# Delta stage of a transformer-like tower: where three tiles' inverses are turned, refilled and solved on VectorE

## The chip, the cores and the metric

One Trainium2 chip, 8 cores. Every core runs the same program on its own batch element (512 tokens by 256 channels), and no core talks to another. The metric is the device time in microseconds of the slowest core.

## What is computed

The tower is five layers, each added to its input: token attention, a gated delta net with a small feed-forward, a mixture of experts, a long convolution and a low-rank feed-forward. The change is in the second. Its reference, cut to what matters (8 heads, DK = DV = 128, 512 steps):

```python
def step(Sst, inp):                      # one token, one head: q, k, v, alpha, beta
    q_t, k_t, v_t, a_t, b_t = inp
    Sst = Sst * a_t[..., None, None]
    kv = jnp.einsum('bhd,bhde->bhe', k_t, Sst)
    delta = (v_t - kv) * b_t[..., None]
    Sst = Sst + jnp.einsum('bhd,bhe->bhde', k_t, delta)
    o_t = jnp.einsum('bhd,bhde->bhe', q_t, Sst) * scale
    return (Sst, o_t)
...
gate = (h @ Wg).reshape(b, s, H, DV)
o = rms_norm(o) * o_norm_w * jax.nn.silu(gate)
x = x + o.reshape(b, s, H * DV) @ Wo
m = ln_scale * rms_norm(x)
y = jnp.square(jax.nn.relu(m @ W_fc)) @ W_proj
return x + y
```

## The kernel before, in words

The 512 steps are taken in NT = 4 tiles of 128 tokens. Within a tile the recurrence is a triangular system, so that each tile needs, for each of its 8 heads, the inverse of a unit lower triangular 128x128 matrix. The kernel gets it in levels: the four 32x32 blocks on the diagonal first, by elimination on VectorE, then 64x64 and 128x128 from those by small products on TensorE.

One tile t goes through these steps (delta_stage, engine in brackets):

- keys_turned, key_products (TensorE), decayed_products (VectorE, L1659, four multiplications): the tile's matrix, in mps.
- fetch_blocks (SP): four transfers write the diagonal blocks to HBM (L1270), four read them back as mblk (L1276), laid out so that the elimination of all heads runs at once. It waits for decayed_products(t).
- start_rows (VectorE, L1677): yrow is filled with its first values. There is one yrow, so it waits until the tile before has left it (rows_out).
- solve_rows(t, first, end) (VectorE): the elimination, 31 steps of a multiplication (L1686) and a subtraction (L1687), each waiting for the one before. It can be cut anywhere into parts. The last step signals rows_done.
- place_rows (SP): four transfers carry yrow to HBM (L1283), and when they have landed four more carry the rows into the diagonal of Y (L1291), which signals rows_in. SP does its work in a written order: fetch_blocks(0), fetch_blocks(1), place_rows(0), fetch_blocks(2), three weights (wo, wfc, wproj), place_rows(1), fetch_blocks(3), place_rows(2), place_rows(3), experts' weights.
- turn_blocks (VectorE, L1699, three transposes): the blocks of Y, turned, into T64. It waits for rows_in, and for the tile before to have used T64. It signals turned.
- level_a32, level_b32, level_a64, level_b64 (TensorE products, copied back by ScalarE): the first of them (L1948) waits for turned.
- scaled_values (VectorE, L1706), from_state (TensorE, L1991 and L1998), residues (VectorE, L1714), deltas (TensorE, L2012), state_steps (L2021), from_deltas (L2032), next_state (VectorE, L1725 or L1729), outputs (L1738 or L1742), output_sums (L1749, L1750), the root on GpSimd (L1321), gated (L1758), outputs_turned, output_products (TensorE, L2049), middle (VectorE, L1764 on), hidden (TensorE, L2064), squared_hidden (VectorE, L1778), down (L2075) and row (L1785): the tile's result and its feed-forward.

The order on each engine is written out by hand, one list of calls for each engine, and an engine takes its instructions strictly in this order; a wait in front of one of them holds all that are behind it. TensorE takes, for t = 1 to 3: from_state(t), outputs_turned(t-1), deltas(t), output_products(t-1), state_steps(t), from_deltas(t), the value projection of tile t+1 in two halves with middle_turned(t-1) between, level_a32(t+1), hidden(t-1), level_b32(t+1), down(t-1), level_a64(t+1), the gate projection, level_b64(t+1). VectorE's list is the one that the diff touches:

Of the kernel before, what the change touches and what calls it, by code (L numbers as in the profile page):

```python
# [77 lines left out]
def bcast(ap, shape):  # L78

    while len(ap.shape) < len(shape):  # L80
        ap = ap.unsqueeze(len(ap.shape))
    return ap.broadcast_to(shape)
# [970 lines left out]
def delta_stage(nc, w, ident, minus_half, resid, residual_norm, used, room, qkvg, wq_rooms, projections, experts,  # L1053
# [15 lines left out]
    with ExitStack() as ctx:  # L1069
# [155 lines left out]
        def of_tri(use):  # L1225
            return tri[:, place[use], :], tb[place[use]]
# [7 lines left out]
        def diagonal(p):  # L1234
            return slice(N32 * p, N32 * (p + 1))
# [361 lines left out]
        def _(dve):  # L1597
            def after(ins):
                vec(dve, ins)
# [45 lines left out]
            def scale_keys(t):  # L1645
                dve.wait_ge(k_root, t + 1)
                if t >= KEPT:
                    for k in range(G):
                        stb[k].wait_full(dve, ("S", t - KEPT, k))
                dve.tensor_tensor(Kn[:, t % KEPT, :, :], Sk[t], bcast(rk[:, t, :], [P, GH, DK]), ALU.mult)\  # L1650
                   .then_inc(k_done, 1)

            def decayed_products(t):
                for k in range(G):
                    of_tri(("decay", t, k))[1].wait_emptied(dve, ("decay", t, k))
                for i in range(4):
                    bank, h = of_tri(("mp", t, i))
                    h.wait_full(dve, ("mp", t, i))
                    ins = dve.tensor_tensor(mps[t % KEPT][:, 2 * i:2 * i + 2, :, :],  # L1659
                                            bank.rearrange("p (h a e) -> p h a e", h=2, a=2),  # L1660
                                            E[:, 2 * i:2 * i + 2, :].unsqueeze(2).broadcast_to([P, 2, 2, P]),
                                            ALU.mult)
                    ins.then_inc(h.free, 1)
                h.wait_emptied(dve, ("mp", t, 3))
                dve.sem_inc(mp_done, 1)
# [6 lines left out]
            def start_rows(t):  # L1672
                if t > 0:
                    dve.wait_ge(rows_out, t * 4 * 16)
                else:
                    dve.wait_ge(masks_in, 2 * 16)
                inv(dve, dve.tensor_copy(yrow[:, :, :], yinit[:, :, :]))  # L1677
                dve.wait_ge(blocks_in[t % 2], (t // 2 + 1) * 4 * 16)

            def solve_rows(t, first, end):  # L1680

                for j in range(first, end):
                    n, r = N32 - 1 - j, j // 4 + 1
                    known = yrow[:, 0:r, j].unsqueeze(2).broadcast_to([P, r, n])
                    coupling = mblk[:, t % 2, j, j + 1:].unsqueeze(1).broadcast_to([P, r, n])
                    inv(dve, dve.tensor_tensor(ytmp[:, 0:r, 0:n], known, coupling, ALU.mult))  # L1686
                    inv(dve, dve.tensor_tensor(yrow[:, 0:r, j + 1:], yrow[:, 0:r, j + 1:], ytmp[:, 0:r, 0:n],  # L1687
                                               ALU.subtract))
                if end == N32 - 1:
                    dve.sem_inc(rows_done, 1)  # L1690

            def turn_blocks(t):
                dve.wait_ge(rows_in, (t + 1) * 4 * 16)
                if t > 0:
                    of_tri(("a64", t - 1))[1].wait_full(dve, ("a64", t - 1))
                else:
                    dve.wait_ge(zeros_done, 1)
                for p, at in ((0, 0), (1, 1), (2, 0)):
                    ins = dve.transpose(T64[diagonal(p), :, diagonal(at)], Y[diagonal(p), t % 2, :, diagonal(p)])  # L1699
                ins.then_inc(turned, 1)  # L1700

            def scaled_values(t):
                dve.wait_ge(root_b_done, 1)
                for f in range(2):
                    fb[f].wait_emptied(dve, ("proj", V_, t, f))
                dve.tensor_tensor(Vs, Vs, bcast(root_b[:, t, :], [P, GH, DK]), ALU.mult).then_inc(vp_done, 1)  # L1706

            def residues(t):
                dve.wait_ge(vp_done, t + 1)
                for k in range(G):  # L1710
                    stb[k].wait_full(dve, ("ks", t, k))
                    for h in range(HG):
                        at = HG * k + h
                        ins = dve.scalar_tensor_tensor(out=R[:, at, :], in0=stateb[:, k, h * P:(h + 1) * P],  # L1714
                                                       scalar=minus_eg[:, t, at:at + 1], in1=Vs[:, at, :],
                                                       op0=ALU.mult, op1=ALU.add)
                    ins.then_inc(stb[k].free, 1)
                stb[G - 1].wait_emptied(dve, ("ks", t, G - 1))
                dve.sem_inc(r_done, 1)
# [13 lines left out]
            def outputs(t):  # L1733
                for k in range(G):
                    bank, h = of_tri(("PW", t, k))
                    h.wait_full(dve, ("PW", t, k))
                    if t == 0:
                        ins = dve.tensor_copy(heads(O, k), split(bank))  # L1738
                    else:
                        _, from_state = of_tri(("qS", t, k))  # L1740
                        from_state.wait_emptied(dve, ("qS", t, k))
                        ins = dve.tensor_tensor(heads(O, k), heads(O, k), split(bank), ALU.add)  # L1742
                    ins.then_inc(h.free, 1)
                h.wait_emptied(dve, ("PW", t, G - 1))
                dve.sem_inc(o_done, 1)

            def output_sums(t):
                dve.wait_ge(squares_o, t + 1)
                after(dve.tensor_reduce(osum[:, :], sq[:, :, :], AXX, ALU.add))  # L1749
                dve.scalar_tensor_tensor(out=osum[:, :], in0=osum[:, :], scalar=1.0 / DK, in1=qterm[:, t, :],  # L1750
                                         op0=ALU.mult, op1=ALU.add).then_inc(reduced_o, 1)

            def gated(t):
                dve.wait_ge(o_root, t + 1)
                for f in range(2):
                    fb[f].wait_emptied(dve, ("proj", G_, t, f))
                for h in range(GH):
                    ins = dve.scalar_tensor_tensor(out=O[:, h, :], in0=O[:, h, :], scalar=ro[:, h:h + 1],  # L1758
                                                   in1=Gs[:, h, :], op0=ALU.mult, op1=ALU.mult)
                ins.then_inc(og_done, 1)  # L1760
# [14 lines left out]
            def squared_hidden(t):  # L1775
                for k in range(2):
                    dve.wait_ge(hid_relu, 2 * t + k + 1)
                    dve.tensor_tensor(heads(hT, k), split(front[:, k, :]), heads(hid, k), ALU.mult)\  # L1778
                       .then_inc(fb[k].free, 1)
                    fb[k].wait_emptied(dve, ("hid", t, k))  # L1780
                    dve.sem_inc(hT_done, 1)
# [14 lines left out]
            LAST_ROW = N32 - 1  # L1796
# [38 lines left out]
            reduce_square(Q_, 3)  # L1835
            start_rows(1)
            decayed_products(2)
            solve_rows(1, 0, 3)
            turn_blocks(0)
            scaled_values(0)  # L1840
            solve_rows(1, 3, LAST_ROW)

            next_state(0)
            outputs(0)
            scale_keys(3)
            output_sums(0)
            start_rows(2)
            solve_rows(2, 0, 4)
            scaled_values(1)
            gated(0)  # L1850
            turn_blocks(1)
            solve_rows(2, 4, 22)
            decayed_products(3)

            for t in range(1, NT):
                residues(t)
                if t == 1:
                    solve_rows(2, 22, LAST_ROW)
                if t == 2:
                    solve_rows(3, 18, LAST_ROW)  # L1860
                middle(t - 1)
                if t < last:
                    next_state(t)
                outputs(t)
                output_sums(t)
                if t < last:
                    turn_blocks(t + 1)
                if t == 1:
                    start_rows(3)
                    solve_rows(3, 0, 4)  # L1870
                squared_hidden(t - 1)
                gated(t)
                if t < last:
                    scaled_values(t + 1)
                row(t - 1)
                if t == 1:
                    solve_rows(3, 4, 18)
# [1148 lines left out]
```

## Time and profile before

| | us |
|---|---|
| median of 3 runs | 549.29 (546.85 to 568.28) |
| profiled execution | 550.03 |
| its span, core 5, the slowest | 548.2 |
| spans of the 8 cores | 534.6 to 548.2 |
| TensorE busy | 462.4 (84%) |
| VectorE busy | 311.0 (57%) |
| ScalarE busy | 278.4 (51%) |

The difference between the profiled execution's time and its span, 1.8 us, lies around the program. All times of events below are in us from the start of that core's span. A row of a timeline gives start and length in us, engine, line, operation, tiles and count, and in brackets how long the engine stood idle before it and for whom it waited. Rows of the same kind that follow each other are merged, so that a count of 4 covers four instructions and a length runs from the first start to the last end.

### The profile page before, as it was taken

How to read it: one execution, taken by the hardware profiler on the slowest of the kernel's cores; microseconds unless marked ns; L12 is line 12 of the kernel's file. 1: busy time of each engine (PE TensorE's matmuls, PEld its weight loads, DVE VectorE, ACT ScalarE, POOL GpSimd, SP SyncE). 2: the span in 40 equal slices, each digit the busy share in tenths (PEclk: the TensorE clock that was granted, in tenths of full speed). 3: DMA queues.
4: the chain of work that ended last, by engine and by line, in shares of the span. 5: the costliest groups of instructions: out<-in, count | busy, mean ns of one | idle time of the engine just before them, and what ended most of it. 6: DMA issues, size and time to landing. Idle time of an engine off the chain costs nothing. (4 is left out here: it accounts for less than half of the span.)

```text
span 548.2 us, 7916 instructions; the slowest of 8 cores (534.6 to 548.2 us)
## 1 busy us (share of the span) xinstructions
PE 462.4 (84%) x2890; PEld 348.3 (64%) x2890; DVE 311.0 (57%) x750; ACT 278.4 (51%) x491; POOL 213.6 (39%) x157
## 2 busy tenths in 40 slices
PE   6846738899699795949989799879999999998977
PEld 4412213337577574737968688767788888896742
DVE  0773615336466789787768733644945555456511
ACT  1488587651746993555444334227555455441042
POOL 6299999970206101010010100276985553103400
PEclk8855957859579997898999989999999999998978
DMA  5476230100070122710300102006386131000001
GB/s 131 164 181 110 53 156 2 43 0 1 18 206 5 45 49 53 246 20 2 64 6 1 20 1 106 0 9 222 93 261 238 31 77 34 1 2 1 1 1 38
DMA packets 38477, 36.89 MB, mean 67 GB/s; under 512 B 22691, under 2 KB 29454, under 8 KB 38438
## 3 DMA queue, kind: packets, MB, share of 16 engines
q1 hardware_dynamic: 38070, 35.79, 23.1%
q10 hardware_dynamic: 368, 0.59, 0.4%
q8 instruction: 23, 0.38, 0.3%
q14 instruction: 16, 0.13, 0.1%
HBM read 30.67 MB, written 5.28 MB: 66 GB/s over the span
## 5 line engine op out<-in xcount | busy, mean ns | idle before, releaser
L810 DVE TENSOR_REDUCE maxima<-scores 128x2 f32<-128x1024 f32 x32 | 38.1, 1220 | 36.8 <-PE scores L864 36.8
L1321 POOL TENSOR_TENSOR ro<-osum,minus_half 128x8 f32<-128x8 f32 x4 | 6.5, 1636 | 129.5 <-DVE osum L1750 129.5
L739 ACT ACTIVATE probs<-scoresT 128x512 f32<-128x512 f32 x64 | 34.7, 595 | 16.5 <-PE scoresT L889 13.1
L889 PE MATMUL scoresT<-qstack,kstack 64*128 64x512 f32 x64 | 26.6, 640 | 19.0 <-ACT probs L739 14.3
L2437 DVE SCALAR_TENSOR_TENSOR pre<-m_ups,b,up 128x512 f32<-128x512 f32 (+1 forms) x27 | 20.1, 745 | 39.5 <-ACT up L2345 39.1
L2345 ACT ACTIVATE up<-m_ups,b 128x512 f32<-128x512 f32 (+1 forms) x27 | 18.5, 685 | 44.4 <-PE m_ups L2517 44.4
L889 PEld LDWEIGHTS scoresT<-qstack,kstack 64*128 64x128 f32 x64 | 12.4, 253 | 33.4 <-ACT probs L739 26.4
L1350 ACT ACTIVATE qkvg<-g_front 128x512 f32<-128x512 f32 x32 | 18.6, 598 | 25.0 <-PE g_front L1899 24.9
L864 PE MATMUL scores<-kstack,qstack 64*128 64x512 f32 x64 | 20.5, 635 | 11.3 <-DVE maxima L810 5.5
L1686 DVE TENSOR_TENSOR ytmp<-yrow,mblk 128x60 f32<-128x60 f32 (+24 forms) x124 | 26.3, 212 | 5.0 <-DMA mblk<-g_blocks 0.3
L1687 DVE TENSOR_TENSOR yrow<-yrow,ytmp 128x60 f32<-128x60 f32 (+24 forms) x124 | 26.2, 211 | 4.3
L899 PE MATMUL heads<-probs,vones 128*32 128x256 f32 x256 | 28.1, 527 | 0.0
L1317 POOL TENSOR_TENSOR rk<-norm,minus_half 128x8 f32<-128x8 f32 x4 | 6.6, 1639 | 53.1 <-DVE norm L1639 53.1
L2424 DVE TENSOR_TENSOR m_hT_lo<-pre,m_hT_hi 128x512 fp32r<-128x512 f32 (+1 forms) x27 | 23.1, 856 | 7.3 <-ACT pre L2331 7.3
L2511 PE MATMUL m_ups<-m_XT_hi,vg_hi 128*128 128x512 f32 (+1 forms) x60 | 24.1, 402 | 1.5 <-DVE pre L2437 0.8
L864 PEld LDWEIGHTS scores<-kstack,qstack 64*128 64x128 f32 x64 | 7.8, 240 | 26.7 <-DVE maxima L810 15.1
L2511 PE MATMUL m_ups<-m_XT_hi,vg_lo 128*128 128x512 f32 (+1 forms) x60 | 23.6, 393 | 0.0
L2285 POOL TENSOR_TENSOR m_rest_lo<-w,m_rest_hi 128x512 fp32r<-128x512 f32 (+1 forms) x12 | 12.9, 1095 | 23.8 <-ACT m_rest_hi L2339 23.8
L1025 POOL TENSOR_TENSOR vg_lo<-qkvg,vg_hi 128x352 fp32r<-128x352 f32 x20 | 20.7, 1063 | 0.4
L2495 PE MATMUL m_outs<-m_rest_hi,m_hT_hi 128*128 128x256 f32 (+1 forms) x72 | 20.5, 284 | 0.0
L2495 PE MATMUL m_outs<-m_rest_hi,m_hT_lo 128*128 128x256 f32 (+1 forms) x72 | 20.3, 282 | 0.0
L2495 PE MATMUL m_outs<-m_rest_lo,m_hT_hi 128*128 128x256 f32 (+1 forms) x72 | 20.1, 280 | 0.0
(404 smaller groups left out, 1341.8 us busy)
## 6 DMA issues: line engine op xcount, KB each, us to landing
qkvg<-in_w SPq DMA_DIRECT2D x9, 704.0 KB, 6.5
w<-in_w2a SPq DMA_DIRECT2D x9, 256.0 KB
staged<-qk_hi SPq DMA_DIRECT2D x8, 256.0 KB, 5.5
mblk<-g_blocks SPq DMA_DIRECT2D x16, 128.0 KB, 2.7
inv<-in_inv SPq DMA_DIRECT2D x1, 2048.0 KB, 13.3
staged<-qk_lo SPq DMA_DIRECT2D x4, 256.0 KB, 5.5
room<-in_Wk SPq DMA_DIRECT2D x1, 1024.0 KB, 7.1
room<-in_Wq SPq DMA_DIRECT2D x1, 1024.0 KB, 9.1
```

Source lines behind the costliest of these rows:

```text
L739: act.activation(probs[:, n % RING, i, :], scoresT[:, i % 2, :], ACT.Exp, scale=0.25)\
L810: dve.tensor_reduce(maxima[:, t, 2 * p:2 * p + 2], scores[:, 2 * (u % 2):2 * (u % 2) + 2, :], AXX, ALU.max).then_inc(score_free, 1)
L864: mm = pe.matmul(scores[:, 2 * (u % 2) + j, :], qstack[rows, p, t * P:(t + 1) * P], kstack[rows, p, :], start=True, stop=True)
L889: pe.matmul(scoresT[:, i % 2, :], kstack[rows, p, t * P:(t + 1) * P], qstack[rows, p, :], start=True, stop=True).then_inc(scoreT_full, 1)
L899: mm = pe.matmul(heads[32 * i:32 * i + 32, g % 2, cols], vones[:, t, 4 * g + i, :], probs[:, n % RING, i, cols], start=(t == 0 and half == ...
L1025: ins = pool.tensor_tensor(self.lo[e % self.RING][:, i, c, :], self.whole[e % 2][:, i, c, :], self.hi[e % self.RING][:, i, c, :].bitcast(F ...
L1686: inv(dve, dve.tensor_tensor(ytmp[:, 0:r, 0:n], known, coupling, ALU.mult))
L1687: inv(dve, dve.tensor_tensor(yrow[:, 0:r, j + 1:], yrow[:, 0:r, j + 1:], ytmp[:, 0:r, 0:n], ALU.subtract))
L2424: dve.tensor_tensor(hT_lo[0:s, e % 2, m, :], pre[0:s, k, :], hT_hi[0:s, e % 2, m, :].bitcast(F32), ALU.subtract).then_inc(hid_done, 1)
L2437: dve.scalar_tensor_tensor(out=pre[0:s, k, :], in0=ups[0:s, k, 1, :], scalar=b13[0:s, e, 1, m:m + 1], in1=up[0:s, k, :], op0=ALU.add, op1= ...
L2495: mm = pe.matmul(outs[:, k, j // 2, (j % 2) * D:(j % 2 + 1) * D], a[0:rows, k, m, j * P:(j + 1) * P], b[0:rows, m, :], start=(m == 0 and i ...
L2511: pe.matmul(ups[0:s, k, i, :], a[e % weights.RING][:, i, c, cols], XT_hi[:, c, :], start=(c == 0 and a is weights.hi), stop=False)
```

## The change

In VectorE's list: the blocks of tile 0 are turned ahead of all steps of tile 1's elimination instead of behind its first three. yrow is refilled for tile 2, and tile 1's blocks are turned, ahead of the sums of tile 0's output; before, the sums, four steps of tile 2, the scaling of the values and the gating of tile 0 stood ahead of the turn. Tile 2's 31 steps are cut as 0 to 4, 4 to 16 and 16 to 31 instead of 0 to 4, 4 to 22 and 22 to 31, the last part behind residues(1). In the loop, turn_blocks(t+1) stands ahead of output_sums(t). No instruction is added or taken away, and no other engine's list is touched.

```diff
             start_rows(1)
             decayed_products(2)
-            solve_rows(1, 0, 3)
             turn_blocks(0)
             scaled_values(0)
-            solve_rows(1, 3, LAST_ROW)
+            solve_rows(1, 0, LAST_ROW)
 
             next_state(0)
             outputs(0)
             scale_keys(3)
+            start_rows(2)
+            turn_blocks(1)
+            scaled_values(1)
             output_sums(0)
-            start_rows(2)
             solve_rows(2, 0, 4)
-            scaled_values(1)
             gated(0)
-            turn_blocks(1)
-            solve_rows(2, 4, 22)
+            solve_rows(2, 4, 16)
             decayed_products(3)
 
             for t in range(1, NT):
                 residues(t)
                 if t == 1:
-                    solve_rows(2, 22, LAST_ROW)
+                    solve_rows(2, 16, LAST_ROW)
                 if t == 2:
                     solve_rows(3, 18, LAST_ROW)
                 middle(t - 1)
                 if t < last:
                     next_state(t)
                 outputs(t)
-                output_sums(t)
                 if t < last:
                     turn_blocks(t + 1)
+                output_sums(t)
                 if t == 1:
                     start_rows(3)
                     solve_rows(3, 0, 4)
```

## Rows read from the trace of the kernel before

**Rows 1.** The page's first line.
```profile
span 548.2 us, 7916 instructions; the slowest of 8 cores (534.6 to 548.2 us)
```
**Rows 2.** Waits, 205 to 345 us: who waited for whom, us, times, longest.
```profile
PE g_tri L1948 <- DVE T L1699: 17.2, 4, 7.5
...
DVE hT L1778 <- ACT Ue L1503: 8.5, 4, 4.6
```
**Rows 3.** Timeline of TensorE: start, length, line, operation [idle before].
```profile
246.97 1.07 PE L1948 MATMUL g_tri<-T,room 32*32 32x32 f32 x32 [7.51 <-DVE T L1699]
...
260.51 1.95 PE L1991 MATMUL g_state<-St,KQ 128*128 128x128 f32 x16
...
264.95 1.95 PE L2012 MATMUL g_state<-RU,Y 128*128 128x128 f32 x16
...
279.74 0.69 PE L1948 MATMUL g_tri<-T,room 32*32 32x32 f32 x32 [1.76 <-DVE T L1699]
280.36 3.84 PE L2064 MATMUL g_front<-MT,wfc 128*128 128x128 f32 x32
...
314.71 0.69 PE L1948 MATMUL g_tri<-T,room 32*32 32x32 f32 x32 [2.36 <-DVE T L1699]
```
**Rows 4.** Timeline of VectorE, tile 0's turn to tile 3's.
```profile
211.54 2.48 DVE L1659 TENSOR_TENSOR room<-g_tri,E 128x512 f32<-128x512 f32 x4
...
215.52 1.33 DVE L1699 STREAM_TRANSPOSE T<-Y 32x256 f32<-32x256 f32 x3
...
218.46 0.22 DVE L1686 TENSOR_TENSOR ytmp<-yrow,mblk 128x54 f32<-128x54 f32 x1
...
231.72 0.18 DVE L1687 TENSOR_TENSOR yrow<-yrow,ytmp 128x8 f32<-128x8 f32 x1
...
238.90 1.22 DVE L1749 TENSOR_REDUCE osum<-sq 128x8 f32<-128x1024 f32 x1 [0.79 <-ACT sq L1491]
...
240.23 0.29 DVE L1677 COPY yrow<-yinit 128x256 f32<-128x256 f32 x1
...
246.94 0.21 DVE L1686 TENSOR_TENSOR ytmp<-yrow,mblk 128x54 f32<-128x54 f32 x1
...
261.67 2.16 DVE L1714 SCALAR_TENSOR_TENSOR RU<-g_state,minus_eg,qkvg 128x128 f32<-128x128 f32 x8 [0.27 <-PE g_state L1991]
...
270.39 0.42 DVE L1764 TENSOR_TENSOR X<-g_front,norm_x 128x256 f32<-128x256 f32 x1 [2.32 <-PE g_front L2049]
...
278.36 1.33 DVE L1699 STREAM_TRANSPOSE T<-Y 32x256 f32<-32x256 f32 x3
...
313.32 1.33 DVE L1699 STREAM_TRANSPOSE T<-Y 32x256 f32<-32x256 f32 x3
```
**Rows 5.** Issues into Y, all four (first, last line); tile 1's, tile 2's last, with landing.
```profile
235.87 3.24 SPq L1291 DMA_DIRECT2D Y<-g_rows  x4
...
L1291 SPq DMA_DIRECT2D Y<-g_rows x1: 450/450/450, 238.7 to 238.7; - x1
...
DMA to landing us min/median/max: 1.8/1.8/1.8
...
L1291 SPq DMA_DIRECT2D Y<-g_rows x1: 448/448/448, 273.4 to 273.4; - x1
...
DMA to landing us min/median/max: 2.2/2.2/2.2
...
310.03 1.78 SPq L1291 DMA_DIRECT2D Y<-g_rows  x4
```
**Rows 6.** Timeline of GpSimd: tile 0's output root.
```profile
240.40 1.64 POOL L1321 TENSOR_TENSOR ro<-osum,minus_half 128x8 f32<-128x8 f32 x1 [28.84 <-DVE osum L1750]
```
**Rows 7.** TensorE by stretch: length, busy, granted clock, DMA share, GB/s.
```profile
316.00:317.00 1.00, 1.00 (x7) 0.50 0.00 0
```
**Rows 8.** Timeline of TensorE on core 7, tile 0's hidden products.
```profile
272.15 5.46 PE L2064 MATMUL g_front<-MT,wfc 128*128 128x128 f32 x32
```
**Rows 9.** DMA issues, 215 to 245 us: count, size, us to landing.
```profile
wproj<-in_Wproj SPq DMA_DIRECT2D x1, 1024.0 KB, 11.2
```

## The prediction

> **What bounds the kernel now.** The page comes first: one execution of 548.2 us on core 5 [rows 1], which with the 1.8 us around it is the 550.0 us of the profiled run. The change is in the delta stage, so the second view is the chain of waits between 205 and 345 us. There TensorE stands still 17.2 us in four stops, at most 7.5 each, and always for the same thing: the first product of a tile's inverse (L1948), which waits for VectorE's turned blocks T (L1699) [rows 2]. The third view is TensorE's timeline: stops of 7.51 us ahead of tile 1's product at 246.97, 1.76 ahead of tile 2's at 279.74, 2.36 ahead of tile 3's at 314.71 [rows 3]. So the stage ends when the turned blocks let it, and the question is what sets the start of turn_blocks: VectorE's own order, or the DMA trip of the rows through HBM. The fourth and fifth views, VectorE's timeline [rows 4] and the transfers into Y [rows 5], answer it. For tile 1 the last of the four transfers starts at 238.7 and lands 1.8 us later, at 240.5, but the turn starts at about 245.6 (its three transposes end just ahead of the 246.94 row). Order decides: 5.1 us. For tile 2 the last lands at 273.4 + 2.2 = 275.6 and the turn starts at 278.36: order again, 2.8 us. For tile 3 the issues end at 310.03 + 1.78 = 311.8, the last of them started some 0.4 before, and with 1.8 to 2.2 it lands between 313.2 and 313.6; the turn starts at 313.32: there the trip decides.
>
> **Tile 0's turn, ahead of three solving steps.** decayed_products(2) ends at 211.54 + 2.48 = 214.02; the turn starts at 215.52 and would start up to 1.35 us sooner [rows 4]. This brings TensorE's tile-0 chain forward by 0 to 1.35 us. VectorE's own work up to the last step of tile 1's rows (231.72 + 0.18 = 231.90) is the same, only reordered, and the rows' trip starts there. The next thing that counts is that landing at 240.5, so I take 0. The cover is the trip of 8.6 us; were it gone, the gain would be 1.35.
>
> **Tile 1's turn, ahead of sums and steps.** Nothing is removed, it is all order. Keys are scaled by 238.1 (0.79 ahead of the 238.90 row), refilling yrow takes 0.3 (0.29 at 240.23), then VectorE stands in front of the rows from 238.4 to 240.5: a new wait of 2.1 us (up to 3.4 with tile 0's gain). Behind it in the queue are the values' scaling, the sums, all solving and gated(0); TensorE waits for none of these but the turn. The first product then starts at 240.5 + 1.4 = 241.9 and not at 246.97, 5.1 sooner.
> What VectorE then does up to tile 2's last row: sums, four steps, scaling, gating and the turn, 246.94 - 238.90 = 8.0, less the refilling of 0.3 that is already done; the 27 other steps, which for tile 1 ran from 218.46 to 231.90, 13.4; one decayed_products 2.48 + 0.15 = 2.6; residues 2.16 + 0.14 = 2.3. Together 26.1 (rounding each term at the end), so rows_done(2) comes at 266.6 instead of 270.39 - 2.32 = 268.1. Three waits could break this. The output root on GpSimd takes 1.64 [rows 6], four steps of 13.4/27 = 0.5 each lie beside it. The residues want TensorE's state product, which started 13.5 behind tile 1's first product (260.51 - 246.97) [rows 3]: 255.4, first half full near 256.4; VectorE arrives about 266.6 - 2.3 - 15 x 0.5 = 256.8. Both fit, by less than half a microsecond. And decayed_products(3) is read by SP's block fetch, which now goes out some 4.5 us sooner and is through before place_rows(2) is due.
> TensorE then reaches deltas(1) at 255.4 + (264.95 - 260.51) = 259.9, 5 us sooner. The 2.32 us that VectorE waits for the output projection at 270.39 go, as that product is 5 us sooner and VectorE 1.5.
>
> **Tile 2's inverse in four parts, and its turn before output_sums(1).** The parts 0 to 4, 4 to 16, 16 to 31 cost the same 31 steps; nine steps become fifteen behind residues(1), where TensorE has 5 us of work of its own. Now the turn is bound by the trip: from the last row to the landing it took 275.6 - 268.1 = 7.5. VectorE is free by 266.6 + 0.2 + (278.36 - 270.39) - 1.3 (the sums, now behind) = 273.5, the landing is at 274.1. So the turn goes from 278.36 to 274.1: 4.2 sooner. The four issues can stall, as in tile 1, where they took 3.24 us and not the 1.78 of tile 3 [rows 5]; tile 1's stall is already in my 240.5, so one in tile 2 would cost 1.4 and the lack of one in tile 1 would give 1.4. I take them as even, take off 0.2 for small gaps, and keep 4.0 (ends 2.6 and 5.4).
>
> **The clock.** TensorE's idle time ahead of tile 2's first product grows: its work before that ended at 279.74 - 1.76 = 278.0, which is 13.0 behind deltas(1); now 259.9 + 13.0 = 272.9, and the product starts at 275.5. That is 2.6 us and not 1.76. Behind the 2.36 us ahead of tile 3 the granted clock stands at 0.50, which is 1.2 GHz, in the stretch 316 to 317 [rows 7], and on core 7 it fell behind tile 2's shorter stop too: the hidden products took 5.46 us there against 3.84 here [rows 3, 8]. VectorE's squarings wait for exactly that (8.5 us in four waits, [rows 2]), so 1.6 us are paid. I expect the fall: 4.0 - 1.6 = 2.4. The ends are no fall (4.0), and a fall on the cost side of both a DMA stall and the clock (1.0).
> The Trainium skill, page "TensorE: Matmul & The Clock Gate", section "HAM oscillation — how this bites in real kernels", says that waits for data between groups of products let the clock be halved again and that the next group then starts cold. By it the sum is 2.4; by this core's own row at tile 2, where 1.76 us of idle time did nothing, 4.0.
>
> **Tile 3's turn before output_sums(2).** The landing decides before and after: gain 0. The sums come 1.4 us later (the turn's length, 240.5 to 241.9), under the longest of the squarings' waits, 4.6 us [rows 2]. Cost 0, and 1.4 if that cover were gone. All behind it, experts' weights included, hangs on this stage's end and moves with it.
>
> **Sum.** 0 + 4.0 - 1.6 + 0 = 2.4 us sooner: the profiled run's 550.0 becomes 547.6, and the median of the runs shown, 549.3, which I count from, becomes 546.9. A measurement of this kernel tells about 2% (11 us) from no change; this is 0.4%.
>
> **Rivals.**
> A second outcome: the clock holds behind tile 2's stop. For it: on this core it held there at 1.76 us. Against: the 2.36 us stop ahead of tile 3. Time 549.3 - 4.0 = 545.3.
> Third, the reordering does nothing measurable, because a core's end is set by tile 3's rows and VectorE reaches them no sooner. Against: VectorE has no idle time of another cause between tile 2's turn and tile 3's last row but the squarings, which move with the turn. Time 549.3.
> Fourth, slower: the new wait in VectorE's queue is paid in full. If the waits that should go (for tile 3's products and for the output projection) stay, rows_done(2) comes at 268.1 + 2.1 = 270.2, the turn at 277.7, only 0.7 sooner, and the clock's 1.6 makes it 0.9 slower: 550.2. It decides as soon as less than 1.0 us of VectorE's later idle time goes. Against it: those waits hang on TensorE's chain, which the turn itself brings forward by 5 us.
> The Trainium skill, page "DMA: Bandwidth & Descriptors", in its practical table on overlapping DMA with compute, advises to issue early and wait on the semaphore late; the change waits early, so by that rule the time is the fourth case's 550.2. At tile 3, where the turn sits on its landing already, this trace shows no cost of it.
> Fifth, slower by more: a row transfer lands late. The longest landing under load is 11.2 us, for a weight of the output part [rows 9], against 2.0: 9.2 more on one trip gives 5.2 slower, 554.5; it decides from 4 us of extra landing. Against: that weight was issued at about 220 and is in before the rows leave at 232.
>
> **Chances.** Forecast 0.45, clock holds 0.27, no change 0.13, wait paid 0.11, late landing 0.04. The likeliest is 546.9. The range must hold the first four cases, with the runs' own spread of some 2 us: 543.3 to 551.3. Faster by over 2% (below 538.3) 0.01, within 0.97, slower (above 560.3) 0.02, since no case reaches either bound and only an unseen one could.
>
> **What would show it.** TensorE's stop ahead of tile 1's first product at 2 to 3 us instead of 7.5, and ahead of tile 2's at 2.5 to 3.5; each turn of tiles 1 and 2 directly behind the landing of its rows, with VectorE idle in front of it; no wait left for the output projection at tile 1; the granted clock at 0.5 in the hidden products behind tile 2's turn; the span from tile 1's last row to tile 2's turn at 42.2 instead of 46.5 us. The prediction is wrong if VectorE waits over 1 us for tile 3's products or the state products ahead of residues(1), or if tile 3's turn is not earlier by what tile 2's hidden part is.

## The result, and the profile after

The changed kernel takes 545.71 us (median of 20 runs) beside 549.35 us of the kernel before (median of 20); the ratio is 0.9936 with a 95% interval of 0.9912 to 0.9960, which is 3.5 us faster (2.2 to 4.8). I had forecast 2.4. A second comparison (e9 below) gave 0.9915 (0.9892 to 0.9938).

The page's first line and two rows of the waits, 205 to 345 us, of the changed kernel on core 5; they answer to [rows 1] and [rows 2]:

```profile
span 545.5 us, 7916 instructions; the slowest of 8 cores (527.8 to 545.5 us)
```
```profile
PE g_tri L1947 <- DVE T L1699: 11.7, 4, 3.3
...
DVE T L1699 <- DMA Y<-g_rows: 7.6, 3, 2.7
```

In sum, TensorE's four stops ahead of a tile's first product fell from 17.2 to 11.7 us, the longest from 7.5 to 3.3. And there is a kind of wait that the trace of before did not have: VectorE itself now stands 7.6 us in front of its turns, for the rows' landing. TensorE's timeline on core 5, for [rows 3] (the changed kernel is one line shorter, so that L1947 here is L1948 there):

```profile
243.12 0.69 PE L1947 MATMUL g_tri<-T,room 32*32 32x32 f32 x32 [2.87 <-DVE T L1699]
...
277.00 0.69 PE L1947 MATMUL g_tri<-T,room 32*32 32x32 f32 x32 [3.13 <-DVE T L1699]
277.62 5.47 PE L2063 MATMUL g_front<-MT,wfc 128*128 128x128 f32 x32
```

Tile 1's stop went from 7.51 to 2.87 us, tile 2's from 1.76 up to 3.13 (tile 3's is 2.41 for 2.36), and the hidden products behind it take 5.47 us for 3.84. The granted clock of a stretch within them shows why (length, busy, clock, DMA share, GB/s): TensorE is busy all the time and has half of its clock, 1.2 GHz.

```profile
279.00:280.00 1.00, 1.00 (x7) 0.50 0.00 0
```

VectorE's timeline on core 5, for [rows 4]:

```profile
241.73 1.33 DVE L1699 STREAM_TRANSPOSE T<-Y 32x256 f32<-32x256 f32 x3 [2.62 <-DMA Y<-g_rows]
...
255.76 2.48 DVE L1659 TENSOR_TENSOR room<-g_tri,E 128x512 f32<-128x512 f32 x4
...
268.15 0.42 DVE L1764 TENSOR_TENSOR X<-g_front,norm_x 128x256 f32<-128x256 f32 x1
...
275.61 1.33 DVE L1699 STREAM_TRANSPOSE T<-Y 32x256 f32<-32x256 f32 x3 [2.32 <-DMA Y<-g_rows]
...
312.25 1.33 DVE L1699 STREAM_TRANSPOSE T<-Y 32x256 f32<-32x256 f32 x3 [2.66 <-DMA Y<-g_rows]
```

The turns of tiles 1, 2 and 3 wait for the transfer, and the wait for the output projection at L1764 is gone. So is one that the kernel before had at L1659, where tile 3's matrix waited for TensorE's products:

```profile
258.21 1.46 DVE L1659 TENSOR_TENSOR room<-g_tri,E 128x512 f32<-128x512 f32 x2 [1.97 <-PE g_tri L1938]
```

The transfers of the rows, out of yrow and into Y, on core 5 of the changed kernel, for [rows 5]:

```profile
234.19 2.48 SPq L1283 DMA_DIRECT2D g_rows<-yrow  x4
238.07 1.98 SPq L1291 DMA_DIRECT2D Y<-g_rows  x4
...
272.16 1.80 SPq L1291 DMA_DIRECT2D Y<-g_rows  x4
```

**A ruler for all runs.** The first transfer out of yrow (L1283) marks a tile's last row, r; the first transpose (L1699) marks its turn, T; the last row update of the stage (L1785) ends it. The table gives the distances between these starts (for the end, its end) in us, worked out from the timelines of all eight cores of one profiled execution, as their mean. The ratios leave out executions in which the clock of a whole die was lowered, and the table leaves out cores that had such a clock all through the stage, two in the run of e4 and two in that of e7.

```
kernel               r0>r1  r1>T1  T1>r2  r2>T2  T2>r3  r3>T3  T3>end  r0>end
before               25.83  13.83  22.77  10.19  27.34   7.83  51.90   159.69
changed              26.24   8.16  26.38   8.50  28.81   7.81  51.49   157.38
e1_turn0             26.07  12.45  22.51  10.19  28.16   7.87  51.34   158.59
e2_cut22             25.99   8.05  26.35   7.56  27.35   7.86  51.48   154.66
e3_sums_first        25.92   8.05  26.41   7.99  28.80   7.90  51.29   156.36
e4_warm2 (6 cores)   26.36   8.01  26.50   8.02  28.68   7.88  51.82   157.25
e5_turn1_alone       25.82   8.39  26.35   9.50  27.74   7.87  51.07   156.73
e6_warm2_half        26.21   8.04  26.44   8.35  27.54   8.10  51.83   156.53
e7 (6 cores)         25.86   8.38  26.35   7.52  27.59   7.82  52.21   155.73
e8                   25.82   7.57  26.35   7.47  27.38   7.77  50.67   153.03
e9 (changed again)   25.98   8.50  26.43   8.14  28.69   7.72  51.28   156.74
e10 (e8 again)       25.87   7.73  26.35   8.14  27.25   8.13  50.88   154.35
```

How it reads: from before to changed, tile 1's turn comes 5.7 us sooner, 3.6 of it is taken back up to tile 2's last row, tile 2's turn gives 1.7 more, and then 1.5 is lost between tile 2's turn and tile 3's rows. The 3.6 is a difference of two things. On core 5 the sums, four steps, scaling and gating, some 6.2 us of work that stood ahead of the turn, now stand behind it; and 2.4 us of waits for TensorE that VectorE had behind the turn (1.97 in the row of L1659 above) are gone, since TensorE got its turned blocks sooner. The stage is 2.3 us shorter. One core's trip varies by a microsecond or more, and the two profiles of the same changed kernel differ by 0.6 in the total (157.38 and 156.74), so differences of the total below that say nothing; the columns T1>r2 and T2>r3 vary least.

### The profile page after: what moved, and what is told of

Its sections match the earlier page's. It is cut to its first block and busy times, and to the rows that moved or that the text cites. A ratio compares the mean times of both kernels' runs of the same rounds, so it can differ in the third digit from the quotient of the medians.

```text
span 545.5 us, 7916 instructions; the slowest of 8 cores (527.8 to 545.5 us)
## 1 busy us (share of the span) xinstructions
PE 470.6 (86%) x2890; PEld 353.0 (65%) x2890; DVE 311.0 (57%) x750; ACT 278.2 (51%) x491; POOL 213.5 (39%) x157
## 5 line engine op out<-in xcount | busy, mean ns | idle before, releaser
L899 PE MATMUL heads<-probs,vones 128*32 128x256 f32 x256 | 29.4, 555 | 0.0
```

The costliest lines, as they stand in the source:

```text
L899: mm = pe.matmul(heads[32 * i:32 * i + 32, g % 2, cols], vones[:, t, 4 * g + i, :], probs[:, n % RING, i, cols], start=(t == 0 and half == ...
```

## The experiments

Theory: the turns of tiles 1 and 2 are bound by VectorE's order before and by the rows' trip after, the steps of tile 2 cost the same wherever they are cut, and the clock takes back 1.5 us. Rivals: the new cut, the swap in the loop or tile 0's turn carries the gain; the slower hidden products are not on the path.

### e1: tile 0's turn alone

```diff
 # on the kernel before
-            solve_rows(1, 0, 3)
             turn_blocks(0)
             scaled_values(0)
-            solve_rows(1, 3, LAST_ROW)
+            solve_rows(1, 0, LAST_ROW)
```

> The kernel before, with tile 0's turn alone moved ahead of tile 1's first three steps. Theory (everything hangs on tile 1's row trip, and tile 1's turn still stands behind sums, steps and gating here): no gain; where the landing of tile 0's rows is late, VectorE waits in front of the turn, so that tile 0's last row to tile 1's last row takes 25.8 us as before on the cores where it has landed and up to 1 us more on the others; TensorE's stop ahead of tile 0's first product shrinks by about 1 us. Time -0.5 to +1 us against before. Rival (the earlier turn brings all of TensorE forward and is part of the gain): 1 to 1.4 us faster, with tile 1's turn to tile 2's turn shorter.

The rival was right in the size, and my theory wrong for this kernel: the stage is 1.1 us shorter. It comes by r1>T1, which falls from 13.83 to 12.45, and not where the rival had it, between the turns of tiles 1 and 2 (32.7 us for 33.0). VectorE's timeline on core 2 shows where it comes from, first of this run, then, on core 5, of the kernel before:

```profile
219.99 1.51 DVE L1725 COPY St<-g_state 128x512 f32<-128x512 f32 x2
```
```profile
233.26 0.69 DVE L1725 COPY St<-g_state 128x512 f32<-128x512 f32 x1 [1.36 <-PE g_state L2021]
```

The state of tile 0 is there when VectorE asks; before, it waited for it. As long as tile 1's turn stands behind the sums and gating, VectorE's own queue is the way to it, and this wait was on that way. Two of the eight cores paid a part of it back in r0>r1, by waiting for tile 0's rows. The clock fell on more cores at tile 2 than before and on fewer at tile 3, which adds 0.8 us to T2>r3 and takes 0.6 off T3>end; the two nearly cancel. This run and e2, e3, e4, e6 and e7 have no ratio and are read from the table alone.

### e2: the cut at 22 again

```diff
 # on the changed kernel
-            solve_rows(2, 4, 16)
+            solve_rows(2, 4, 22)
...
-                    solve_rows(2, 16, LAST_ROW)
+                    solve_rows(2, 22, LAST_ROW)
```

> The changed kernel with tile 2's steps cut at 22 again and not at 16, so that six steps (3.1 us) stand ahead of decayed_products(3) and residues(1) instead of behind. Theory of the prediction (all of VectorE's steps lie on the way from tile 1's rows to tile 2's, wherever they are cut; residues(1) 3 us later only eats TensorE's slack): tile 1's last row to tile 2's turn stays at 43.0 us (mean of the cores) or grows by up to 1, and, since TensorE's work before the turn ends 3 us later, its stop ahead of tile 2's first product shrinks from 3.1 to 5.0 us to 1 to 2 us and the clock holds: tile 2's turn to tile 3's back from 36.6 to 35.1. Time 0.5 to 1.5 us faster than the changed kernel. Rival (the new cut is what brings the gain, since it frees TensorE's deltas earlier): tile 1's last row to tile 2's turn grows by 2 to 3 us and most of the gain over before is gone.

The mechanism of the theory held, and the rival fell. T1>r2 is 26.4 us with either cut, to a tenth: where the steps are cut does not matter to tile 2's last row. T2>r3 falls from 28.81 to 27.35, since the clock holds on all eight cores. Three numbers missed: TensorE's stop shrank further than to 1 to 2 us, and from tile 1's last row to tile 2's turn it took 42.0 us and not 43.0 or more, as the trip of tile 2's rows was 0.9 shorter; and with it the stage is 2.7 us shorter than in the changed kernel's first profile and 2.1 shorter than in its second, more than the 0.5 to 1.5 that I gave. Whether the shorter trip belongs to the cut is not shown: e7 and e8, with the same cut, have it too, and e10 does not. TensorE on core 5, then VectorE on the same core:

```profile
274.61 0.69 PE L1947 MATMUL g_tri<-T,room 32*32 32x32 f32 x32
275.23 3.84 PE L2063 MATMUL g_front<-MT,wfc 128*128 128x128 f32 x32
```
```profile
267.11 0.42 DVE L1764 TENSOR_TENSOR X<-g_front,norm_x 128x256 f32<-128x256 f32 x1 [1.43 <-PE g_front L2048]
...
273.08 1.33 DVE L1699 STREAM_TRANSPOSE T<-Y 32x256 f32<-32x256 f32 x3 [0.82 <-DMA Y<-g_rows]
```

TensorE has no stop left ahead of the product (0.7 us on core 0), since its deltas come 3 us later and its work runs up to the turn or past it. VectorE has a wait of 1.43 us for the output projection again, and it costs nothing, since the landing at 273.08 still decides.

### e3: sums ahead of the turn in the loop

```diff
 # on the changed kernel
+                output_sums(t)
                 if t < last:
                     turn_blocks(t + 1)
-                output_sums(t)
```

> The changed kernel with output_sums(t) ahead of turn_blocks(t+1) again inside the loop. Theory (the landing of tile 2's rows comes 2.3 to 4.2 us after VectorE has finished outputs(1), and the sums with their wait for ScalarE take 2.8): on cores where the wait is longest nothing is lost, on the others up to 0.6 us; mean 0 to 0.4 us slower than the changed kernel; at tile 3 nothing. Rival (this swap is a part of the gain of its own): 1.4 us slower at each of the two turns, 2 to 3 us in all.

The rival falls: nothing near 2 us is lost, and the stage is no longer than the changed kernel's. Beyond that the run can't tell. r2>T2 came out at 7.99 us against 8.50 and 8.14 in the two profiles of the changed kernel, the other way than expected and inside what the landings vary by. On five cores it stands at 7.73 or 7.74 us, with no wait in front of the turn: that is VectorE's own way through outputs and sums. With the turn first it goes down to 7.1 where the landing is early (7.08 to 8.27 in e2). So the swap is worth some 0.6 us at the most, on some cores.

### e4 and e6: 22, then 12 idle products ahead of tile 2's first product

The idle products multiply the identity with itself, and nothing reads what they give.

```diff
 # on the changed kernel; e6 has 12
             def level_a32(t):
-                pe.wait_ge(turned, t + 1)
                 out, hand = of_tri(("a32", t))
                 hand.wait_free(pe, ("a32", t))
+                for i in range({2: 22}.get(t, 0)):
+                    pe.matmul(out[:, 0:P], ident[:, :], ident[:, :], start=True, stop=True)
+                pe.wait_ge(turned, t + 1)
```

> The changed kernel with 22 products of the identity with itself (128x128, about 2.5 us together), into the bank of the coming product, ahead of TensorE's wait for tile 2's turn; they compute nothing that is used. Theory (TensorE's stop of 3.1 to 5.0 us ahead of tile 2's first product lets the granted clock fall, and the hidden products behind it are on the path): hidden products of tile 0 back from 5.4 to 3.84 us on most cores, tile 2's turn to tile 3's from 36.6 to 35.1 us, time 1 to 1.6 us faster than the changed kernel. Rival (the slow stretch is hidden by VectorE's steps, or idle time isn't what lowers the clock): the hidden products or the distance of the turns stay, time unchanged.

It came out between the two: the hidden products are back at 3.84 us on all six cores of the table, and T2>r3 stays at 28.68. TensorE's timeline on core 3 shows that I had the size of the filling wrong by a factor of two, as each product stands in the trace as two passes (x44):

```profile
260.33 5.07 PE L1945 MATMUL g_tri<-ident 128*128 128x128 f32 x44
265.33 0.69 PE L1949 MATMUL g_tri<-T,room 32*32 32x32 f32 x32
265.96 3.84 PE L2065 MATMUL g_front<-MT,wfc 128*128 128x128 f32 x32
```

5.07 us is longer than the stop. On this core the turn had ended at 262.24 + 1.33 = 263.57, and the product starts 1.8 us later. The clock was won and about the same time given back. So e6 repeats it with 12:

> The changed kernel with 12 instead of 22 idle products ahead of the wait for tile 2's turn. In the run with 22 each one took two passes of 0.11 us, 5.1 us together and longer than the stop, so that they themselves held the first product back. With 12 they take 2.8 us, less than the shortest stop of 3.1. Theory (the clock's fall costs the 1.5 us between tile 2's turn and tile 3's last row): that distance falls from 28.8 to 27.2 to 27.6 us on the cores whose stop is about 3 us, and stays near 28.8 on cores where 2 us of stop are left and the clock falls all the same; mean 27.4 to 28.0. Rival (the clock isn't the cause, as 22 products kept it and the distance stayed at 28.8): 28.8 on all cores.

T2>r3 falls to 27.12 to 27.15 on six cores and stays at 28.77 and 28.74 on cores 6 and 7. Core 0, then core 6, where the 24 passes take 2.84 us as well and end at 269.60:

```profile
272.45 2.84 PE L1945 MATMUL g_tri<-ident 128*128 128x128 f32 x24
275.61 0.69 PE L1949 MATMUL g_tri<-T,room 32*32 32x32 f32 x32 [0.32 <-DVE T L1699]
276.24 3.84 PE L2065 MATMUL g_front<-MT,wfc 128*128 128x128 f32 x32
```
```profile
271.93 0.69 PE L1949 MATMUL g_tri<-T,room 32*32 32x32 f32 x32 [2.33 <-DVE T L1699]
272.56 5.46 PE L2065 MATMUL g_front<-MT,wfc 128*128 128x128 f32 x32
```

Where 0.32 us of the stop are left the clock holds, where 2.33 are left (a late landing) it falls; over all cores it holds with up to 1.29 us left and falls with 1.77 (core 7) and 2.33. Nothing but idle time was replaced, so this shows both that filling the stop keeps the clock and that the 1.6 us are on the path.

### e5: tile 1's turn alone

```diff
 # on the kernel before
             scale_keys(3)
-            output_sums(0)
             start_rows(2)
-            solve_rows(2, 0, 4)
+            turn_blocks(1)
             scaled_values(1)
+            output_sums(0)
+            solve_rows(2, 0, 4)
             gated(0)
-            turn_blocks(1)
             solve_rows(2, 4, 22)
```

> The kernel before with one part of the change alone: yrow's refilling, tile 1's turn and the scaling ahead of output_sums(0). Tile 0's turn, the cut at 22 and the order in the loop are those of before. Theory (tile 1's turn is the part that gains, and the later cut lets TensorE stand still too long): tile 1's last row to its turn 8.1 us (13.8 before), from there to tile 2's last row 26.4, from there to tile 2's turn 8.5 to 9.2, because the turn waits behind the sums, and from there to tile 3's last row 27.2 with the clock held. Tile 0's last row to the end of the stage 155 to 156 us, that is 1.5 to 2.5 us better than the changed kernel's 157.4 and 4 to 5 better than the 159.7 of before. Rival (the parts need each other): 157 or more.

This one part makes the stage 3.0 us shorter than before (156.73 for 159.69), which is all that the whole change gives (157.38, and 156.74 in its second profile). The ratio is 0.9924 with a wide interval, 0.9845 to 1.0002, so that the times alone would not show it. r1>T1 is 8.39, T1>r2 26.35, as said. It missed at two places, and so the total of 155 to 156: r2>T2 is 9.50, above the 8.5 to 9.2 that I gave, and T2>r3 27.74 and not 27.2, since the clock fell on three of the eight cores though the stop was 1.76 us on all.

### e7, e8 and the pair e9, e10: a better version

e7 is e2 with tile 0's turn behind three steps again. e8 adds 9 idle products ahead of tile 3's first product, with the wait for the turn behind them as in e4.

```diff
 # on the changed kernel
+            solve_rows(1, 0, 3)
             turn_blocks(0)
             scaled_values(0)
-            solve_rows(1, 0, LAST_ROW)
+            solve_rows(1, 3, LAST_ROW)
...                                              # cut at 22 as in e2; in level_a32, e8 alone:
+                for i in range({3: 9}.get(t, 0)):
+                    pe.matmul(out[:, 0:P], ident[:, :], ident[:, :], start=True, stop=True)
```

> The changed kernel with the cut at 22 and with tile 0's turn behind three steps again, as before. Theory (with tile 1's turn on its landing, tile 0's earlier turn gives nothing and now and then waits): tile 0's last row to tile 1's last row 25.8 us on every core instead of 25.9 to 27.2, tile 1's last row to its turn unchanged at 8.1, though TensorE's state product of tile 0 comes a microsecond later; tile 0's last row to the stage's end 0 to 0.3 us under that of the cut at 22 alone, 154.7. Rival (tile 0's turn is worth 1.1 us, as it was alone): 155.8.

r0>r1 is 25.8 us on all six cores but one, where yrow could be refilled only 0.3 us later, as its old rows left late, and tile 1's turn still waits for its landing on each of them. The total came out at 155.73, the number of the rival, but by other columns: of the 1.1 us over e2, 0.7 is T3>end, where the clock fell on five of the six cores. So this run alone decides nothing; in e8 and e10, with the same order, r1>T1 is 7.57 and 7.73, the lowest of all, with VectorE waiting for the landing (0.3 to 2.2 us), so that tile 0's earlier turn brings nothing once tile 1's turn is early.

> The kernel of e7 with 9 idle products (2 passes of 0.11 us each, 2.0 us together) ahead of TensorE's wait for tile 3's turn, where it stands 2.2 to 2.6 us in every kernel so far and the clock falls on about half of the cores. Theory (idle time ahead of a product lowers the clock): the hidden products of tile 1 take 3.84 us on all cores, tile 3's turn to the stage's end 50.7 us on all cores instead of 50.7 or 52.3, mean 0.8 us less than in e7. Rival (the fall is set by something else there): 52.3 on half of the cores still, or the products hold back the first product and it is 51 or more everywhere.

The clock holds at tile 3 as well: all eight cores have T3>end at 50.66 to 50.70 us, 1.5 less in the mean than in e7 (I had said 0.8, for a clock that falls on half of the cores; in e7 it fell on five of six). The stage takes 153.0. The ratio to before is 0.9884 (0.9831 to 0.9937).

> The changed kernel, unaltered, on the same chip and beside the same runs of the kernel before as e10. Theory: tile 0's last row to the stage's end 157 to 158 us as in its first profile, 0.5% faster than before (ratio 0.992 to 0.997). Rival (the first profile's cores were a lucky or unlucky draw of landings and clock): the stage off by over 1.5 us.

> The kernel of e8 unaltered (changed kernel, tile 2 cut at 22, tile 0's turn behind three steps, 9 idle products ahead of tile 3's first product). Theory (the late cut and the idle products keep the clock at both stops, tile 1's early turn brings the rest): 153 us from tile 0's last row to the stage's end, ratio to before 0.985 to 0.992, 3.5 to 5 us under the changed kernel of e9. Rival (e8's eight undisturbed cores were a lucky draw of the clock): hidden products of tile 1 at 5.4 us on some cores, 154 to 155 us.

Beside the same runs of before (549.19 us), the changed kernel has 545.38 us and a ratio of 0.9915 (0.9892 to 0.9938), a little under the 0.992 to 0.997 that I gave, as its stage of 156.74 is a little under the 157 to 158. e10 has 541.03 us and 0.9852 (0.9829 to 0.9875): 1.5% under the kernel before and, by the two ratios, 3.5 us under the changed one, with intervals that do not touch. On core 7 of e10 the idle products (18 passes, 2.17 us) end 0.24 us before tile 3's first product starts.

The stage came out at 154.35, inside the rival's 154 to 155, but only in part for its reason. The clock fell at tile 3 on one core: on core 1 the turn came 9.05 us after the last row, 1.57 us of the stop outlasted the filling, and T3>end was 52.32. Core 0 had the same with 1.91 us left, and there the clock held. Most of the 1.3 us over e8 are longer trips at tiles 2 and 3 (8.14 for 7.47, 8.13 for 7.77).

## Why the prediction held, and where its steps did not

- **What bounds the kernel** held: order for tiles 1 and 2, the trip for tile 3. After the change each of these turns sits on its landing, and r3>T3 did not move (7.83, 7.81). One sign that I had named for a wrong prediction, a wait of VectorE over 1 us for tile 3's products or ahead of residues(1), stayed away: on all cores of both profiles of the changed kernel it is at most 0.3 us.
- **Tile 0's turn, "so I take 0"**, missed twice, and its two errors have opposite signs. The earlier wait costs 0.4 us in the mean (r0>r1 from 25.83 to 26.24), as the rows of tile 0 have not landed on some cores: on core 7, with the longest r0>r1 (27.15), VectorE stood 0.95 us in front of this turn, and 0.58 ahead of refilling yrow. I had priced the gain and not the wait. And alone (e1) it is worth about 1.1 us, a gain that tile 1's early turn covers in the whole change. The cover that I named, the trip, is the right one.
- **Tile 1's turn**: 5.1 forecast, 5.7 measured in the mean. VectorE's work up to tile 2's last row: 26.1 forecast, 26.4 measured, the same within 0.3 us on nearly every core of every run with that order. None of the three waits that could have broken it came. TensorE's stop ahead of tile 1's first product is 2.8 to 3.6 us over the cores, for 2 to 3 forecast.
- **Tile 2's turn**: the trip was mis-sized. I took 7.5 us from one core's rows; the mean is 8.50 (7.52 on that core). The trace of before could have warned me: from tile 2's last row to its landing it has 7.4 us on core 5, the shortest of the eight, and 7.9 in the mean. "I take them as even" was half right: tile 1's trip is 8.16 in the mean where I had 8.6. Together both turns gave 3.8 us for the 4.0 forecast, and this nearness is in part luck: 0.6 us more at tile 1 and 1.0 less at tile 2. I also left a wait of 1.48 us for ScalarE in VectorE's way to this turn, though it belongs to the sums, which move behind; VectorE stood 2.3 to 4.2 us in front of the landing and not 0.6.
- **"The parts cost the same 31 steps"** is right for VectorE and wrong for the whole. I priced the new cut at nothing and the clock as something that comes with the early turn. e2 shows that the cut is what opens TensorE's stop: at 22, with the turns as early, the stop is gone on seven cores, 0.7 us on the eighth, and the clock holds on all.
- **The clock** fell as forecast, on eight cores of eight (seven of eight in e9), and costs 1.47 us in the mean for 1.6 (on a core where it had held before, 1.6). The stop was mis-sized: 3.1 to 5.0 us over the cores, for 2.6, by the longer trip. That the fall is on the path is shown by e6. At tile 3, which I had left unchanged, the clock fell on four cores instead of six, a gain of 0.4 that no step of mine has. This looks like a draw and not like an effect of the change: behind stops of 2.1 to 2.7 us there, e2 has four cores too, and e3 and e9 have three. The Trainium skill, page "TensorE: Matmul & The Clock Gate", section "HAM oscillation — how this bites in real kernels", has the rule that waits for data between groups let the clock be halved again. The traces agree behind most of the longer stops: behind 2.9 to 5.0 us at tile 2 it fell on 15 cores of 16. The row of tile 2 before the change, where 1.76 us did nothing on this core, was the weaker witness: e5 has three cores where the same 1.76 us did it.
- **The waits in VectorE's queue**, the fourth rival, were not paid: the waits for TensorE that had to go for it went. The Trainium skill, page "DMA: Bandwidth & Descriptors", section "Rules for kernel authors", advises to wait late on a transfer; here the turn waits 2.6 us in VectorE's queue (241.73) and the stage is shorter, since another engine stood behind the wait. The second rival fell by its mechanism, though its time, 545.3, lies nearer to the measured 545.7 than my 546.9: the number alone could not have told the two apart. The third and the fifth fell too: the time did change, tile 3's rows moved with tile 2's turn, and no landing in the two profiles of the changed kernel was more than 2.8 us late.

The sum by columns is 3.8 - 1.5 - 0.4 + 0.4 = 2.3 us in the stage, and 3.0 in e9. The measured times say 3.5 and 4.7, with intervals that reach down to 2.2 and 3.4. The time is that of the slowest of eight cores, whose spans differ by 14 to 18 us within the two profiled executions, while the table is a mean of the cores. The spans of all cores, in the executions that the ratio of e9 counts, say where the rest lies: their mean falls from 541.0 to 538.8 us, by 2.2, and the slowest core's from 547.2 to 543.1, by 4.1. So the work of a core became shorter by about what the table has, and the rest is that the slowest core lay less far above the mean; why it did is open. In e10 the mean of the cores falls by 7.2 us and the stage by 5.3; those 1.8 us are open too.

## What to carry to other kernels

An instruction that releases another engine on the critical path belongs at its data's arrival, even if its own engine then stands still in front of it; work that nobody waits for belongs behind it. But a cut that lets the released engine run ahead may open a stop elsewhere: place such a cut where the engine's own work just lasts until its next release, and look at the granted clock behind each stop. Where a fall of the clock is paid, a filling of idle products paid in these runs when it was shorter than the stop, counted in the trace's passes and not in products.

## What the runs showed of the hardware

- The granted clock can fall to one half behind a stop of 1.76 us: ahead of tile 2's first product it did so on 1 core of 8 before, on 5 in e1 and on 3 in e5, with the same products around it. At 2.9 to 5.0 us (the changed kernel, twice) it fell on 15 cores of 16, at 0 to 0.7 us (e2) on none. The length of this stop alone does not decide: it held behind 3.15 us on core 2 of e9 and behind 2.44 us on core 2 of e3.
- A float32 product of 128x128 by 128 columns stands in the trace as two passes of some 0.115 us (e4: 22 products, 44 passes in 5.07 us).
- The same four small transfers into Y are issued in 1.78 to 3.24 us, with no pattern that these runs show; from the first transfer behind a tile's last row to the start of its turn it took 7.1 to 10.2 us where the turn waited for the landing.
